# Own orders for each attention stage, bias rows padded with zeros, the last stage's biases moved ahead

**Trace summary.** One profiled execution on the slowest core, in us unless ns is written; L12 is line 12 of the kernel. 1 busy time (PEld: TensorE's weight loads), 2 busy tenths in 40 slices (PEclk: granted clock), 3 DMA queues, 4 the chain that ended last, 5 costly groups with the idle time before them and its releaser, 6 DMA issues.

```text
span 120.8 us, 2262 instructions; the slowest of 8 cores (117.8 to 120.8 us)
## 1 busy us (share of the span) xinstructions
PE 112.2 (93%) x806; PEld 70.8 (59%) x806; DVE 74.7 (62%) x294; ACT 59.9 (50%) x180; POOL 31.5 (26%) x57
## 2 busy tenths in 40 slices
PE   7999999989999999999998999998999999989990
PEld 2364565455674466553444794645576758879770
DVE  6436965766353784589997485569748756243322
ACT  5505950285548682045665535738604845647300
POOL 4100953030101075106873301108530201100000
PEclk9999999999999999999999999999999999999655
DMA  4796999983000000000000000000000000000000
GB/s 104 156 283 195 305 327 340 348 302 144 5 0 0 0 0 0 5 0 0 3 0 3 5 0 0 0 0 0 5 0 0 0 0 3 5 3 0 0 0 22
DMA packets 2174, 7.74 MB, mean 64 GB/s; under 512 B 753, under 2 KB 1521, under 8 KB 1777
## 3 DMA queue, kind: packets, MB, share of 16 engines
q1 hardware_dynamic: 2018, 7.53, 19.9%
q10 hardware_dynamic: 144, 0.07, 0.2%
HBM read 7.53 MB, written 0.07 MB: 63 GB/s over the span
## 4 chain that ended last, share of the span: by engine, by line
PE 78%; DVE 11%; ACT 6%; issue 2%; POOL 1%; DVEq 0%; POOLq 0%
PE PS L794 15%; PE PS L1055 5%; PE PS L1149 4%; PE PS L1089 4%; PE PS L994 4%; PE PS L812 3%; ACT E L683 3%; PE PS L1183 3%; PE PS L1039 3%; PE PS L1141 3%; PE PS L1133 3%; PE PS L984 2%; PE PS L1124 2%; PE PS L1064 2%; DVE MX L1452 2%; PE PS L1112 2%
## 5 line engine op out<-in xcount | busy, mean ns | idle before, releaser
L794 PE MATMUL PS<-zero_b 128*128 128x512 bf16 x99 | 30.5, 416 | 0.9 <-POOL zero_b L508 0.9
L794 PEld LDWEIGHTS PS<-zero_b 128*128 128x128 bf16 x99 | 10.5, 115 | 10.3 <-issue 5.2
L518 POOL TENSOR_TENSOR rstd<-var_eps,minus_half 128x1 f32<-128x1 f32 x10 | 5.5, 551 | 34.0 <-DVE var_eps L1303 34.0
L683 ACT ACTIVATE E<-PS,MX 128x128 f32<-128x128 f32 (+1 forms) x36 | 9.4, 367 | 4.3 <-DVE MX L1446 3.1
L628 ACT ACT_TABLE_LOAD x8 | 10.3, 1283 | 0.1
L1452 DVE TENSOR_REDUCE MX<-PS 128x4 f32<-128x308 f32 (+2 forms) x18 | 8.7, 531 | 1.8 <-PE PS L994 0.7
L633 ACT ACTIVATE X<-PS 128x128 f32<-128x128 f32 x9 | 2.5, 278 | 11.2 <-DVE stats L1299 11.2
L576 POOL TENSOR_TENSOR HS<-E 128x256 f32<-128x256 f32 (+1 forms) x6 | 3.8, 635 | 16.2 <-ACT E L683 16.2
L683 ACT ACTIVATE EC<-PS,MX 128x77 f32<-128x77 f32 x24 | 5.4, 357 | 4.9 <-DVE MX L1452 4.9
L1310 DVE TENSOR_SCALAR XN<-X,mean_var,rstd 128x128 f32<-128x128 f32 x10 | 3.5, 347 | 6.9 <-POOL rstd L518 6.9
L1503 DVE COPY PT<-PS 128x512 f32<-128x512 f32 (+2 forms) x10 | 6.3, 630 | 1.7 <-PE PS L1055 1.7
(11 more groups left out here) (249 smaller groups left out, 248.6 us busy)
## 6 DMA issues: line engine op xcount, KB each, us to landing
W<-in_w SPq DMA_DIRECT2D x1, 2052.5 KB, 22.1
W<-in_w SPq DMA_DIRECT2D x1, 1920.0 KB, 12.7
W<-in_w SPq DMA_DIRECT2D x1, 1600.0 KB, 18.0
W<-in_w SPq DMA_DIRECT2D x1, 832.0 KB, 6.7
W<-in_w SPq DMA_DIRECT2D x1, 256.0 KB, 4.8
W<-in_w SPq DMA_DIRECT2D x1, 192.0 KB, 4.4
W<-in_w SPq DMA_DIRECT2D x1, 128.0 KB, 2.3
TABLES<-in_tables SPq DMA_DIRECT2D x1, 128.0 KB, 12.6
```

Source lines behind the costliest of these rows:

```text
L518: pool.tensor_tensor(rstd[:, :], var_eps[:, :], minus_half[:, :], ALU.pow).then_inc(rstd_done.sem, 1)
L683: ins = act.activation(dst[:, j, :], scores_at(p, c, j, j + 1), ACT.Exp, bias=MX[:, c, j:j + 1])
L794: pe.matmul(bank(at, 0, 512), zero_b[:, :].broadcast_to([P, P]), zero_b[:, :].broadcast_to([P, 512]), start=True, stop=True)
```

**Old kernel.**

| what | us |
|---|---|
| time, median of 3 runs | 122.57 (122.33 to 122.58) |
| profiled execution, its own time | 122.55 |
| span of its slowest core (7) | 120.8 |
| TensorE busy | 112.2 (93%) |
| VectorE busy | 74.7 (62%) |
| ScalarE busy | 59.9 (50%) |
| GpSimd busy | 31.5 (26%) |
| TensorE on the chain that ended last | 78% of the span |

**Task.**

```python
x = L0(x, cond, ctx)   # self-attention, cross-attention over 77 tokens, GELU MLP
x = L1(x, cond, ctx)   # windowed self-attention, top-16 cross-attention, SwiGLU
x = L2(x, cond, ctx)   # rope self-attention with mask, cross-attention, GELU MLP
x = L3(x, cond, ctx)   # one-head prototype attention, router, three experts, gate
# every sub-layer of L0 to L2, with shift, scale and gate from the condition:
h = (x - mean) / sqrt(var + EPS) * (1 + scale) + shift
x = x + gate * sublayer(h)
# L3, the last stage:
combined = concat([nx, evidence, anchor])          # anchor: the condition, same for all tokens
h = silu(combined @ e_w1 + e_b1)                   # three experts, 256 wide each
routed = sum((h @ e_w2 + e_b2) * softmax(combined @ router_W + router_b))
g = sigmoid(silu(combined @ gate_w1 + gate_b1) @ gate_w2 + gate_b2)
return x + g * (routed @ out_w + out_b)
```

**Modification.**

- The softmax stages 0, 1, 3, 6 and 7 each get an order of their own on TensorE, VectorE, ScalarE and GpSimd. The subtraction of maxima on TensorE stays for chunk 2 of stage 1 and chunk 3 of stage 3. GpSimd halves three or four chunks for the sums instead of two. Some copies of transposed weights move from ScalarE to VectorE.
- In the self and rope stages the second half of the first scores is computed behind the scores of chunk 1. The window stage splits the first chunk only.
- The top-16 stage gets an explicit order, with other filling.
- Fewer matmuls of zeros: `IDLE` is shorter, and those behind the transposed sums go.
- Rows used as one-row operands get 128 partitions, zero but for the first; the load of the rows moves to ScalarE's queue, behind a memset on GpSimd.
- Epsilon enters as a third (count, mean, variance) triple of the statistics, so no instruction adds it.
- In the last stages the biases of gate, experts and router are written to PSUM ahead of the prototype stage's projection, and the condition's part of the hidden layer is seven one-column products in the top-16 stage, which become part of the activation's bias.

```diff
-IDLE = {"start": 14, "cols": 1, "norm": {1: 3, 2: 2, 3: 4, 4: 4, 5: 2, 6: 3, 7: 1, 8: 1}, "modulate": {0: 3},
-        "maxima": {SELF: 0, CROSS: 2, WINDOW: 0, TOP: 0, ROPE: 3}, "exps": {WINDOW: 1, ROPE: 1}, "search": 1, "turned": 2,
-        "scores": {1: 2, 3: 1, 4: 1, 6: 1}}
+IDLE = {"start": 14,
+        "cols": 2,
+        "norm": {3: 1, 4: 1, 6: 1, 7: 1},
+        "modulate": {0: 2, 1: 3, 2: 3, 7: 0},
+        "maxima": {ROPE: 2, TOP: 2},
+        "scores": {1: 1, 4: 2, 6: 1}}
...
-BY_HEAD = {SELF: (0, 1, 2), ROPE: (0, 1, 2), WINDOW: (0, 1, 2), CROSS: (0, 1, 2)}
...
+SUBTRACTED = {1: (2,), 3: (3,)}
+HALVED = {0: 3, 1: 4, 3: 3, 6: 3, 7: 3}
+TOTALS = {0: 3, 1: 2, 3: 3, 4: 3, 6: 3, 7: 3}
+TOP_HALVED = 2
...
-        ROWS1 = sb("ROWS1", [1, NROW * P + NE])
+        ROWS1 = sb("ROWS1", [P, NROW * P + NE])
...
-                pool.wait_ge(var_ready.sem, var_ready.count(p))
-                pool.tensor_tensor(rstd[:, :], var_eps[:, :], minus_half[:, :], ALU.pow).then_inc(rstd_done.sem, 1)
+                pool.wait_ge(aggr_done.sem, aggr_done.count(p))
+                pool.tensor_tensor(rstd[:, :], mean_var[:, 1:2], minus_half[:, :], ALU.pow).then_inc(rstd_done.sem, 1)
...
                     act.activation(HE[:, j, :], hidden_block(j), ACT.Silu,
-                                   bias=vcol(3, "hidden", j)).then_inc(hidden_ready, 1)
+                                   bias=HB[:, j:j + 1]).then_inc(hidden_ready, 1)
...
-                    for j in range(NHB - 1):
-                        if j == HID:
-                            pe.wait_ge(x_saved.sem, x_saved.count(p))
-                            pe.wait_ge(e2o_read, 1)
-                        hidden_part(j, 2, True, False)
+                    pe.matmul(gate2_out, ones_f[:, :], row(ROW[3, "gate2"]), start=True, stop=True)
+                    for e in range(NE):
+                        pe.matmul(expert_out(e), ones_f[:, :], BEO[:, e, :], start=True, stop=True)
                     pe.wait_ge(vw_last_read, 1)
...
+                    pe.matmul(router_logits, ones_f[:, :], router_bias, start=True, stop=True)
+                    logits_part(2)
...
                     for c in range(1, NCH):
                         scores_of_heads(p, c, 0, CH).then_inc(s_done.sem, 1)
-                    scores_of_heads(p, 0, half, CH).then_inc(second_half_scored.sem, 1)
+                        if c == 1:
+                            scores_of_heads(p, 0, half, CH).then_inc(second_half_scored.sem, 1)
...
-                pe.matmul(bank(BX, 0, P), ones_f[:, :], row(ROW[3, "gate2"]), start=True, stop=False)
-                pe.wait_ge(hidden_ready, 1)
-                pe.matmul(bank(BX, 0, P), HE[:, 0, :], w(3, "gate2"), start=False, stop=True).then_inc(gate2_done, 1)
                 for e in range(NE):
-                    pe.matmul(bank(e, 0, P), ones_f[:, :], BEO[0:1, e, :], start=True, stop=False)
...
+                        elif p == 7:
+                            transposes(p, 0)
+                            transposes(p, 1)
+                            transposes(p, 2)
+                            values(p, 0)
+                            transposes_last(p, 0)
+                            transposes_last(p, 1)
+                            values(p, 1)
+                            values(p, 2)
+                            values(p, 3)
+                            turn_rsum(p)
...
+            dve.memset(stats[:, :, 6:8], 0.0)
+            for pair in range(2):
+                dve.memset(stats[:, pair, 8:9], P * EPS[2 * pair])
```

More of the change, by code:

```diff
@@ L306, in bank, with row @@
             return PS[0:rows, i, a:b]
-        def row(i, n=1):
-            return ROWS1[:, i * P:(i + n) * P]
+        def row(i, n=1, rows=P):
+            return ROWS1[0:rows, i * P:(i + n) * P]
         router_bias = ROWS1[:, NROW * P:]
@@ L367, in build, with counted @@
         max_done = event("max_done", SOFTMAX, NCH)
-        sub_done = [event(f"sub_done{c}", [kind for kind in SOFTMAX if c not in BY_HEAD[kind]]) for c in range(NCH)]
+        def counted(name, of):
+            e = Event(sem(name), (), 0)
+            for p in range(len(PHASES)):
+                e.base[p + 1] = e.base[p] + of.get(p, 0)
+            return e
+        sub_done = [counted(f"sub_done{c}", {p: int(c in cs) for p, cs in SUBTRACTED.items()}) for c in range(NCH)]
         exp_done = event("exp_done", SOFTMAX, NCH)
@@ L383, in build @@
         pv_done = event("pv_done", HEADS)
[L384 to L391, removed]
+        half_sum = counted("half_sum", HALVED)
+        top_half_sum = counted("top_half_sum", {PHASES.index(TOP): TOP_HALVED})
+        quarter_sum = counted("quarter_sum", {p: HALVED[p] for p in (0, 6)})
+        totals_done = counted("totals_done", TOTALS)
         rsum_ready = event("rsum_ready", HEADS)
@@ L529, in fold_biases @@
                     n = NGATES[l]
-                    biases = row(ROW[l, "m2" if l == 0 else "so"], n).rearrange("p (r d) -> p r d", d=P)
+                    biases = row(ROW[l, "m2" if l == 0 else "so"], n, 1).rearrange("p (r d) -> p r d", d=P)
                     ins = pool.tensor_tensor(biases, biases, GATES[0:1, l, 0:n, :], ALU.mult)
@@ L600, in _ @@
                 if kind in SOFTMAX:
[L601 to L605, removed]
-                if kind == TOP:
[L607 to L612, removed]
+                    if p in (0, 3, 6):
+                        add_halves(p, 0)
+                        add_halves(p, 1)
+                        add_halves(p, 2)
+                        fold_biases(p)
+                        fold(p)
+                    elif p == 1:
+                        add_halves(p, 0)
+                        add_halves(p, 1)
+                        add_halves(p, 2)
+                        add_halves(p, 3)
+                    elif p == 7:
+                        add_halves(p, 0)
+                        add_halves(p, 1)
+                        add_halves(p, 2)
+                if kind == TOP:
+                    select(p, 0, CH)
+                    select(p, 1, CH)
+                    add_top_halves(p, 0)
+                    add_top_halves(p, 1)
+                    select(p, 2, CH)
+                    select(p, 3, CH // 2)
                 if p in ROWS_AT:
@@ L622, in _ @@
             act.activation(table_probe[:, 1:2], table_probe[:, 0:1], ACT.Silu)
+            act.wait_ge(rows_cleared, 1)
+            act.dma_start(ROWS1[0:1, :], rows).then_inc(loaded["rows"], 16)
             act.wait_ge(loaded["first"], 16)
@@ L759, in _ @@
                 if kind in SOFTMAX:
[L760 to L766, removed]
-                if kind == TOP:
-                    for c in range(NCH - 2):
-                        top_exps(p, c, 0)
-                        top_exps(p, c, 1)
+                    if p in (0, 1, 6):
+                        exps(p, 0)
+                        exps(p, 1)
+                        exps(p, 2)
+                        exps(p, 3)
+                        copy_pt(p, 2)
+                        copy_last_pt(p, 0)
+                        copy_last_pt(p, 1)
+                    elif p == 3:
+                        exps(p, 0)
+                        exps(p, 1)
+                        exps(p, 2)
+                        exps(p, 3)
+                        copy_pt(p, 1)
+                        copy_pt(p, 2)
+                        copy_last_pt(p, 0)
+                    elif p == 7:
+                        exps(p, 0)
+                        exps(p, 1)
+                        exps(p, 2)
+                        exps(p, 3)
+                        copy_pt(p, 2)
+                        copy_last_pt(p, 1)
+                if kind == TOP:
+                    top_exps(p, 0, 0)
+                    top_exps(p, 0, 1)
+                    top_exps(p, 1, 0)
+                    top_exps(p, 1, 1)
+                    top_exps(p, 2, 0)
                     copy_pt(p, 0)
-                    top_exps(p, 2, 0)
                     top_exps(p, 2, 1)
+                    top_exps(p, 3, 0)
                     copy_pt(p, 1)
-                    top_exps(p, 3, 0)
                     top_exps(p, 3, 1)
@@ L1018, in scores @@
                         scores_of_heads(p, c, 0, CH).then_inc(s_done.sem, 1)
-                    scores_of_heads(p, 0, half, CH).then_inc(second_half_scored.sem, 1)
+                        if c == 1:
+                            scores_of_heads(p, 0, half, CH).then_inc(second_half_scored.sem, 1)
                     return
[L1021 to L1030, removed]
+                if kind == WINDOW:
+                    half = CH // 2
+                    pe.wait_ge(km_ready.sem, km_ready.count(p, 1))
+                    for c in range(WIN_HALVED):
+                        scores_of_heads(p, c, 0, half)
+                    pe.wait_ge(km_ready.sem, km_ready.count(p, 2))
                     for c in range(NCH):
-                        if c not in BY_HEAD[kind]:
```

(193 more changed lines are left out.)

226 lines of the change are left out of this document (135 added, 91 removed).

**Estimate beforehand.** Most of the chain of waits was taken to run over TensorE, with normalisation and softmax links on other engines. Gains of 2.3 + 0.8 + 1.6 + 0.5 - 0.2 = 5.0 us gave 117.5 us, range 115.0 to 120.2 us.

**Outcome.** New time over old: 0.915, so faster.

The kernel after the change takes 112.21 us (median of 4 runs, 111.75 to 112.40) beside 122.56 us before: a ratio of 0.915, 95% interval 0.912 to 0.919, so 10.35 us less. The prediction had 117.5 us, with 115.0 to 120.2.

The account below looks back on a forecast made before the run.

Parts of the forecast that it names:

- this part of the change at nothing: Padding of one-row operands: the prediction's sum has no term for it.
- The four groups of one-row products in the last stage: Last stage's chain: bias products of 0.41 + 0.49 + 0.72 + 0.72 us move ahead of the projection, 2.3 us gained.
- 0.8 us more for the condition's products and the way to the logits: Prototype stage: its transpose no longer waits for condition products, and the way to its logits is shorter, 0.8 us gained.
- The clock was read from TensorE's busy share: Clock taken as 1.00 with TensorE busy 7.46 of 8 us, and 0.54 in the last 8.8 us, busy 5.84.
- The risk named, that less filling lets it fall: Clock falling in the middle too: 6.0 us added, 123.5 us; strongest way to a slower kernel, slower having 0.07.
- Epsilon's instruction: Normalisations, VectorE between aggregate and GpSimd's power: 154 ns, with hand-over 0.2 us each, in eight of ten, 1.6 us gained.
- The attention orders: Attention stages: fewer maximum products and earlier scores against three last chunks exponentiated by head; 0.5 us gained, 0.2 lost.
- 0.2 us was to be lost: Top-16 stage: a longer chain of totals costs 0.2 us.
- Direction: Whole kernel: faster by over 0.2% had 0.90, within 0.2% 0.03, slower 0.07.
- The sum of 5.0 us: Whole kernel: 2.3 + 0.8 + 1.6 + 0.5 - 0.2 = 5.0 us gained, so 117.5 us.
- the rearrangement counted at 3.1 us: Last stages: 2.3 us for the moved bias products and 0.8 us for condition products and the shorter way to logits.

**Why the prediction was wrong.**

The main cause is the padding of the bias rows. The prediction put this part of the change at nothing, and that is the step that failed: with zero-padded rows alone, TensorE's instructions and their order unchanged, the kernel took 117.09 us beside 122.50, 5.4 of the 10.35 us. Two things are gained through it. In the last stage the clock, at 0.54 of full speed over the final 8.8 us before, stays at 1.00. And bias pairs that held TensorE 0.41 us hold it 0.22 us, there and in the stages ahead. The last two stages fall from 14.55 to 10.86 us by both, and 1.7 us go ahead of them, where the clock was full before too. So of the 5.4 us the shorter pairs are at least 2.8 (1.7 ahead, and 1.1 between the gate's pair and the second expert's end) and the clock at least 1.4 (in that same stretch); the other 1.2 were not parted. With the one-row operands put back into the new kernel the clock fell again, on some cores and at another place, which cost such a core 1.4 us, and the pairs cost every core 0.7 us.

- *The four groups of one-row products in the last stage were counted in full, 2.3 us, and 0.8 us more for the condition's products and the way to the logits.* This step failed too. Moved alone, with one row, they left the kernel at 122.49 us beside 122.50. The last two stages got 0.9 us shorter and one normalisation 0.3, but that run lost 1.3 us by doing the condition's products in a lump, and the clock fell earlier, near 106 to 109 us of the trace on all cores, where before it was about 112 to 114 us. Moved on top of padded rows, with the epsilon already changed and the condition's products spread, they gave 0.8 us. The 0.72 us that two of the groups showed was the half clock, not the place they stood in, and padding had taken that already.
- *The clock was read from TensorE's busy share: full at 7.46 of 8 us, 0.54 at 5.84 of 8.8.* The reading was misleading: the padded kernel has the same 7.46 of 8 us in the same window and keeps its clock to the end. The risk named, that less filling lets it fall, did not come: with 55 instead of 99 matmuls of zeros it is 1.00 throughout. Putting the old filling back into the new kernel cost 1.4 us, and did not even hold the clock everywhere: one core of the profiled execution had a fall to 0.50 in the top-16 stage.
- *Epsilon's instruction was counted at 0.2 us in eight of ten normalisations, 1.6 us.* Mis-sized: taken out of the kernel with padded rows, it gave some 0.5 us (117.09 to 116.55, with 0.4 us of it seen in the normalisations). One normalisation got 0.18 us shorter and three 0.05 to 0.07; in the others filling and setup products ended last. What shortened the normalisations most is the removal of filling: with the new orders the nine take 17.00 us with the old filling and 15.37 without it. An instruction can end a wait only where nothing queued beside it lasts as long.
- *The attention orders were to nearly cancel: 0.5 gained, 0.2 lost.* Mis-sized. The six attention bodies fell by 2.1 us from the kernel with padded rows, epsilon and rearranged last stage to the kernel after: 0.4 us each in the self and rope stages, 0.6 and 0.5 in the first cross stage and the window stage, 0.2 in the last cross stage, nothing in top-16, where 0.2 us was to be lost. The orders did this and not the filling: with the old filling back in the new orders the bodies are as short (67.04 us on a core at full clock, 67.11 after). Which of the reordered instructions did it was not taken apart.
- *Direction* was right: faster. The sum of 5.0 us was half of what came.

The Trainium skill's page "TensorE: Matmul & The Clock Gate" (Part 1: The HAM clock gate) says that the array runs at half of its clock by default and after idle time, and at the full 2.4 GHz when busy. The two levels agree with the 0.50 and 1.00 here. That idleness is what lowers it fits the fall in the kernel with the old filling put back, behind 2.24 busy us of 4, but not the fall before the change, behind a stretch shown as busy 7.46 of 8; there the measurement decides.

The same page of the Trainium skill (Part 2, Step-by-step) says that a weight load's time goes by columns and not rows. This case agrees: a load for the output's bias takes 182 ns in the mean with one row and 196 with 128. The page of the Trainium skill also says, in that section, that loads may be pulled ahead of running products. That is seen here for the padded loads only, which start 0.10 us ahead of their product.

**What to carry to other kernels.**

Products with a single row of bias look cheap and are dear: here a pair of them took 0.41 us, nearly as long as two pairs with 128 rows, and the clock fell behind them where zero-padded rows kept it. Before time seen at a half clock is credited to a move, ask whether the move or something else brings the clock back: the rearrangement counted at 3.1 us gave 0.8 us once padding had brought it back. When an instruction is taken out of a chain that others were padded to match, take out the padding with it: here the instruction gave some 0.5 us and the filling 1.4. And a run that shows no change may be a gain and a loss of its own; the times of its parts tell.

**What was not expected of the hardware.**

- The granted clock went to 0.50 behind one-row products in a TensorE that the trace shows as busy, and did not with the same list and zero rows added: in four executions of the padded kernel no core's mean was under 0.996, where before it the slowest core had 0.962 to 0.967. It does not take a long group of them: on core 0 before the change the clock fell 0.7 us behind the start of the first pair of the last stage. Nor do they have to go on: with the pairs moved ahead, two cores stayed at 0.50 for 8 us without any. What the chip counts was not measured.
- Which core falls, and when, changes from execution to execution. In the traces the costly falls came on cores that started late. In the profiled execution before the change, the first transpose came at 6.89 to 7.43 us on the five cores of 120.6 to 120.8 us, and at 5.99 to 6.20 on the three cores whose clock fell later and that took 117.8 to 118.0; with one-row operands in the new orders it came at 7.45 to 7.61 us on the cores that fell and at 6.09 to 6.58 on the others. A late start is not enough: at 7.37 and 7.45 us the padded kernel kept its clock. Why the start matters was not tested. As the slowest core is the time, a fall on one of eight is paid in full.
- Why a one-row pair takes 0.41 us was not settled. That its weight load starts with its product instead of ahead of it is what the trace shows.
